# A recommender tower's pair products: products inside groups packed into 53 quads, MLP steps in batches of one tile, one look-up group fewer

**Trace summary.** How to read it: one execution, slowest core, us unless ns; L and a number is a source line. 1 busy time by engine, 2 the same in 40 slices (tenths; PEclk the granted TensorE clock), 3 DMA queues, 4 the chain that set the end, 5 groups by cost and what they waited for, 6 DMA issues and landing times.

```text
span 1171.1 us, 11082 instructions
## 1 busy us (share of the span) xinstructions
PE 756.2 (65%) x4752; PEld 197.9 (17%) x4752; DVE 581.6 (50%) x576; ACT 69.4 (6%) x85; POOL 444.3 (38%) x471
## 2 busy tenths in 40 slices
PE   2221092555567782967668862677786596999999
PEld 0000020111111120211112210111121121222223
DVE  3000181655557761545546651444465595777750
ACT  3000010000000000001001000000011000000001
POOL 6777227353454045453254164555531505000000
PEclk9555596788879895978789895888898798999999
DMA  8000130010000100001000100001010000000000
GB/s 307 13 13 13 41 121 13 6 45 7 8 10 8 39 8 10 7 10 43 5 10 7 41 11 8 10 9 45 10 44 4 10 2 9 1 1 1 1 1 0
DMA packets 18777, 27.89 MB, mean 24 GB/s; under 512 B 8420, under 2 KB 15972, under 8 KB 17064
## 3 DMA queue, kind: packets, MB, share of 16 engines
q0 software_dynamic: 14848, 7.63, 4.4%
q1 hardware_dynamic: 2432, 13.57, 3.2%
q10 hardware_dynamic: 1448, 5.98, 1.4%
HBM read 27.14 MB, written 0.01 MB: 23 GB/s over the span
## 4 chain that ended last, share of the span: by engine, by line
PE 42%; another core or an unknown queue 33%; DVE 15%; issue 8%; ACT 1%; DMA 1%; ACTq 0%; DVEq 0%; SPq 0%
PE tps L470 18%; DVE prods L449 13%; PE zps L492 10%; PE mlp_ps L536 7%; PE mlp_ps L519 4%; PE tps L536 2%; DVE hot L394 1%; DMA ids<-in_hot_ids 1%; ACT h1s L304 0%; PE zps L479 0%; ACT ids L316 0%; DVE eT L406 0%; ACT zs L297 0%; ACTq L348 0%
## 5 line engine op out<-in xcount | busy, mean ns | idle before, releaser
L449 DVE TENSOR_TENSOR prods<-tps,eT 128x1024 f32<-128x1024 f32 (+1 forms) x440 | 498.8, 1170 | 422.1 <-remote 246.8
L284 POOL DMA_INDIRECT rows<-in_table,idx x464 | 443.6, 956 | 544.1 <-DVE eT L406 386.8
L470 PE MATMUL tps<-eT,weights 32*128 32x512 f32 x1680 | 278.5, 708 | 231.1 <-DVE prods L449 140.5
L492 PE MATMUL zps<-prods,select 128*32 128x512 f32 x1680 | 255.5, 654 | 14.3 <-ACT zs L297 13.8
L519 PE MATMUL mlp_ps<-hot,parts 128*32 128x512 bf16 x1056 | 98.4, 419 | 134.1 <-issue 86.0
L470 PEld LDWEIGHTS tps<-eT,weights 32*128 32x128 f32 x1680 | 75.3, 201 | 416.1 <-DVE prods L449 256.4
L394 DVE TENSOR_SCALAR hot<-ids,code 128x2048 bf16<-128x2048 int16 x88 | 63.2, 755 | 119.8 <-remote 112.8
L536 PE MATMUL mlp_ps<-zs,w1s 128*128 128x512 f32 x182 | 98.0, 651 | 31.7 <-ACT h1s L304 25.6
L492 PEld LDWEIGHTS zps<-prods,select 128*32 128x32 f32 x1680 | 36.0, 111 | 203.9 <-issue 102.6
L519 PEld LDWEIGHTS mlp_ps<-hot,parts 128*32 128x32 bf16 x1056 | 34.3, 103 | 211.1 <-issue 133.5
L536 PEld LDWEIGHTS mlp_ps<-zs,w1s 128*128 128x128 f32 x182 | 31.3, 196 | 97.7 <-issue 68.0
(11 more groups left out here) (26 smaller groups left out, 42.5 us busy)
## 6 DMA issues: line engine op xcount, KB each, us to landing
ids<-in_hot_ids SPq DMA_DIRECT2D x10, 1024.0 KB
rows<-in_table,idx POOLq DMA_INDIRECT x464
w1s<-in_w ACTq DMA_DIRECT2D x1, 1792.0 KB, 7.3
zs<-in_hot_table SPq DMA_DIRECT2D x3, 512.0 KB, 7.9
weights<-in_wt ACTq DMA_DIRECT2D x1, 1216.0 KB
zs<-in_hot_ids SPq DMA_DIRECT2D x1, 1024.0 KB
weights<-in_wt ACTq DMA_DIRECT2D x1, 960.0 KB
weights<-in_wt ACTq DMA_DIRECT2D x1, 704.0 KB
```

The source lines that it names most:

```text
L284: pool.indirect_dma_start(rows[:, k % ROW_SLOTS, m * EMB:(m + 1) * EMB], None, table, bass.IndirectOffsetOnAxis(ap=idx[:, g, t, m:m + 1], ...
L449: dve.tensor_tensor(prods[:, at % PROD_SLOTS, there[0]:there[-1] + 1, :], tps[:, pair, there[0] % 2:there[-1] % 2 + 1, :], eT[:, (t * GROU ...
L470: last = pe.matmul(tps[:, (2 * at + half) % PAIR_BANKS, r % 2, :], weights[part, n, :], eT[part, (t * GROUPS + g) % ET_SLOTS, :], start=Tr ...
L492: last = pe.matmul(zps[EMB * r:EMB * (r + 1), :], select[:, off:off + EMB], prods[:, at % PROD_SLOTS, r, :], start=kt < KT - 1 and n == fi ...
```

**Timings so far.**

| what | us |
|---|---|
| median of 3 runs | 1173.61 (1171.38 to 1179.51) |
| the profiled execution | 1172.9 |
| its span | 1171.1 |
| TensorE matmuls busy in it | 756.2 |
| VectorE busy | 581.6 |
| GpSimd busy | 444.3 |
| ScalarE busy | 69.4 |
| mean granted TensorE clock | 0.831 |

**Reference program.**

```python
def _L0_rec_ref(embeddings, W):
    vi = embeddings[:, _I_IDX, :]                 # 780 pairs of 40 fields
    vj = embeddings[:, _J_IDX, :]
    return jnp.einsum('bke,kef,bkf->bk', vi, W, vj)
...
# 2048 rows, 40 tables of 1000 to 125000 rows x 32, dense_ctx (2048, 16)
e = jnp.stack([tbl_0[ids[:, 0]], tbl_1[ids[:, 1]], ..., tbl_39[ids[:, 39]]], axis=1)
z = _L0_rec_ref(e, L0_rec_W)                      # (2048, 780)
h = jnp.concatenate([z, dense_ctx], axis=1)       # (2048, 796)
h = jnp.maximum(h @ W_top1 + b_top1, 0.0)         # 512
h = jnp.maximum(h @ W_top2 + b_top2, 0.0)         # 256
y = h @ W_top3
return y
```

**Patch.**

- The products inside groups are packed: those of groups 0 and 1 into two quads (of 4 and 2 rows), those of each further four groups into three full quads. A chunk has 53 quads for 55. The rows of one half of a quad may now belong to different groups, and VectorE then multiplies them in two instructions of one row each for one of two rows. The packed quads stand behind the quads of their last group; the full quads keep their order.
- TensorE works in cycles of two quads: first products of quad n, sum of n-1, first products of n+1, sum of n, then the sides. Sums run one quad behind.
- MLP steps are laid out in batches of two or three of one output tile, at most one batch in a cycle unless the cycle is empty of others.
- Look-ups serve 3, 3, 2, 2 groups of the chunks for 3, 3, 2, 3: 10 groups are looked up and 30 gathered.
- At the start the SyncE queue loads the first part of the table ahead of the first ids and carries the weights as well (before, ScalarE's queue did); the last three loads of weights wait until the first eight one-hot units are made; ScalarE rounds the first table part ahead of shortening the ids; the first two units are made from the 32-bit ids; four units of the third look-up are made and used around the first quad.

```diff
--- before.py
+++ after.py
@@ -21,25 +21,76 @@
...
 PER_KT = EMB // Q
-KT = -(-QUADS // PER_KT)
 DENSE_ROW = Q * (PER_KT - 1)
 M1, M2 = HID1 // PART, HID2 // PART
+def plan_quads():
+    def inside(g, rs):
+        others = [q for q in range(Q) if q not in rs]
+        return [(r, (g, g, tuple(sorted(rs[at + 1:] + others)))) for at, r in enumerate(rs)]
+    def packed(a, b, c, d):
+        a, b, c, d = inside(a, [0, 1, 2]), inside(b, [3, 0, 1]), inside(c, [2, 3, 0]), inside(d, [1, 2, 3])
+        return [dict(a + b[:1]), dict(b[1:] + c[:2]), dict(c[2:] + d)]
+    quads = []
+    for g in range(1, GROUPS):
+        quads += [{r: (g, c, tuple(range(Q))) for r in range(Q)} for c in range(g)]
+        if g == 1:
+            a, b = inside(0, [0, 1, 2]), inside(1, [2, 3, 0])
+            quads += [dict(a[:2] + b[:2]), dict(a[2:] + b[2:])]
+        elif (g - 1) % Q == 0:
+            quads += packed(*range(g - Q + 1, g + 1))
+    return quads
+QUAD = plan_quads()
+QUADS = len(QUAD)
+TOTAL = CHUNKS * QUADS
+KT = -(-QUADS // PER_KT)
+assert QUADS % PER_KT < PER_KT and sum(len(qs) for quad in QUAD for _, _, qs in quad.values()) == PAIRS
+def groups_of(n):
+    return {g for entry in QUAD[n].values() for g in entry[:2]}
+def first_quad(g):
+    return next(n for n in range(QUADS) if g in groups_of(n))
+def last_quad(g):
+    return [n for n in range(QUADS) if g in groups_of(n)][-1]
+def halves_of(n):
+    halves = []
+    for half in range(2):
+        there = [(r, QUAD[n][r][1]) for r in (2 * half, 2 * half + 1) if r in QUAD[n]]
+        if len(there) == 2 and there[0][1] == there[1][1]:
+            halves.append([(there[0][1], there[0][0], there[1][0])])
+        else:
+            halves.append([(c, r, r) for r, c in there])
+    assert all(halves)
+    return halves
 
 
 ROW_SLOTS, ET_SLOTS, PROD_SLOTS = 6, 13, 3
 PAIR_BANKS = 3
 TRANSPOSE_AHEAD = 2
-SUMS_BEHIND = 2
 
 LOADS = [(0, 3), (3, 10), (10, 21), (21, 36), (36, QUADS)]
 
 
...
 LAYERS = [(KT, M1), (M1, M2), (M2, 1)]
@@ -58,7 +109,7 @@
 HOT_FIELDS = [0, 2, 4, 7, 8, 11, 13, 18, 20, 23, 26, 31]
 PERM = HOT_FIELDS + [f for f in range(FIELDS) if f not in HOT_FIELDS]
 HOT_GROUPS = len(HOT_FIELDS) // Q
-HOT_COUNT = (3, 3, 2, 3)
+HOT_COUNT = (3, 3, 2, 2)
 HOTS = [(t, g) for t in range(CHUNKS) for g in range(HOT_COUNT[t])]
 GATHERED = [(t, g) for t in range(CHUNKS) for g in range(HOT_COUNT[t], GROUPS)]
 
@@ -66,60 +117,62 @@
 HOT_SLOTS = 4
 
 
-def quad(n):
-    g = max(g for g in range(GROUPS) if g * (g + 1) // 2 <= n)
-    return g, n - g * (g + 1) // 2
-def quad_of(g, c):
-    return g * (g + 1) // 2 + c
+def batches(steps):
+    tiles = {}
+    for step in steps:
+        tiles.setdefault(step[1:4], []).append(step)
+    cut = []
+    for tile in tiles.values():
+        starts = list(range(0, len(tile) - 1, 2))
+        cut += [tile[a:b] for a, b in zip(starts, starts[1:] + [len(tile)])]
+    return cut
 
 
 def plan_sides():
 
 
-    sides = {(t, n): [] for t in range(CHUNKS) for n in range(QUADS)}
+    sides = {at: [] for at in range(0, TOTAL, 2)}
     for u in range(UNITS):
-        sides[0, u // 3].append(("hot", 2, u))
+        if u >= HOT_SLOTS:
+            sides[0].append(("hot", 2, u))
     for t in range(CHUNKS):
-        mlp = [("mlp",) + step for step in MLP_STEPS] if t > 0 else []
-        ahead = [[("hot", h, u) for u in range(UNITS)] for h, (t_, _) in enumerate(HOTS) if t_ == t + 1]
+        mlp = [("mlp", t - 1) + step for step in MLP_STEPS] if t > 0 else []
+        ahead = [[[("hot", h, u)] for u in range(UNITS)] for h, (t_, _) in enumerate(HOTS) if t_ == t + 1]
         first = LAYERS[0][0] * LAYERS[0][1]
-        work = mlp[:first] + sum(ahead[:1], []) + mlp[first:] + sum(ahead[1:], [])
-        costs = [SIDE_COST[item[0]] for item in work]
-        a, b = SIDE_QUADS[t > 0]
+        work = batches(mlp[:first]) + sum(ahead[:1], []) + batches(mlp[first:]) + sum(ahead[1:], [])
+        costs = [sum(SIDE_COST[item[0]] for item in block) for block in work]
+        a, b = (t * QUADS + n for n in SIDE_QUADS[t > 0])
+        cycles = [at for at in sides if a <= at < b]
         done = 0
-        for n in range(a, b, SIDE_STEP):
-            share = sum(costs) * min(1.0, (n + SIDE_STEP - a) / (b - a))
-            while done < len(work) and (sum(costs[:done + 1]) <= share + 1e-6 or n + SIDE_STEP >= b):
-                sides[t, n].append(work[done])
+        for cycle, at in enumerate(cycles):
+            share = sum(costs) * (cycle + 1) / len(cycles)
+            while done < len(work) and sum(costs[:done]) + costs[done] / 2 <= share:
+                if sides[at] and work[done][0][0] == "mlp":
+                    break
+                sides[at] += work[done]
                 done += 1
         assert done == len(work)
     return sides
 
 
 
-SIDE_COST = {"mlp": 0.9, "hot": 0.7}
-SIDE_QUADS = [(12, 54), (3, 53)]
-SIDE_STEP = 2
+SIDE_COST = {"mlp": 0.9, "hot": 0.82}
+SIDE_QUADS = [(8, QUADS - 1), (3, QUADS - 1)]
 SIDES = plan_sides()
 
 
...
 def wait(engine, semaphore, count):
...
@@ -230,13 +278,15 @@
 
             if k >= ET_SLOTS:
                 t, g = divmod(k - ET_SLOTS, GROUPS)
-                engine.wait_ge(multiplied, 2 * (t * QUADS + quad_of(GROUPS - 1, g) + 1))
-        def group_there(engine, t, g):
-            if g < HOT_COUNT[t]:
-                engine.wait_ge(hot_drained, hots_until(t, g))
-            else:
-                engine.wait_ge(transposed, gathered_until(t, g))
+                engine.wait_ge(multiplied, 2 * (t * QUADS + last_quad(g) + 1))
+        def groups_there(engine, t, n):
+            for g in sorted(groups_of(n)):
+                if first_quad(g) == n and g < HOT_COUNT[t]:
+                    engine.wait_ge(hot_drained, hots_until(t, g))
+                elif first_quad(g) == n:
+                    engine.wait_ge(transposed, gathered_until(t, g))
 
         block = ctx.enter_context(nc.Block())
 
@@ -252,20 +302,34 @@
                 wait(sp, reduced, (t - 1) * QUADS + PER_KT * (KT - 1) + 1)
                 sp.dma_start(dense_s[:, :], dense[:, t * CHUNK:(t + 1) * CHUNK]).then_inc(dense_loaded, 16)
 
+            def load_weights(a, b):
+                for (from_, to), loaded in list(zip(LOADS, w_loaded))[a:b]:
+                    sp.dma_start(weights[:, from_:to, :], wt[:, from_:to, :]).then_inc(loaded, 16)
+            def load_table(g):
+                sp.dma_start(raw_parts[g], hot_table[:, g]).then_inc(hot_table_loaded[g], 16)
             sp.dma_start(idx[:], ids).then_inc(ids_loaded, 16)
             sp.dma_start(base[:], bases).then_inc(ids_loaded, 16)
+            load_table(0)
             load_ids(0)
-            sp.dma_start(raw_parts[0], hot_table[:, 0]).then_inc(hot_table_loaded[0], 16)
+            load_table(1)
             load_ids(1)
-            for g in range(1, HOT_GROUPS):
-                sp.dma_start(raw_parts[g], hot_table[:, g]).then_inc(hot_table_loaded[g], 16)
+            load_weights(0, 1)
+            load_table(2)
+            load_weights(1, 2)
             for t in range(CHUNKS):
-                load_dense(t)
                 for h in range(2, len(HOTS)):
                     if max(0, HOTS[h][0] - 1) == t:
 
-                        sp.wait_ge(ids_short, h if h > 2 else 1)
+                        if h == 2:
+                            sp.wait_ge(hot_made, UNITS)
+                        else:
+                            sp.wait_ge(ids_short, h)
                         load_ids(h)
+                    if h == 2 and t == 0:
+                        load_weights(2, len(LOADS))
+                load_dense(t)
 
         @block.gpsimd
         def _(pool):
@@ -329,46 +393,39 @@
                 slot_free(act, t * GROUPS + g)
                 act.activation(eT[:, (t * GROUPS + g) % ET_SLOTS, :], mlp_ps[:, :], ACT.Copy).then_inc(hot_drained, 1)
 
-            def load_weights(a, b):
-                for (from_, to), loaded in list(zip(LOADS, w_loaded))[a:b]:
-                    act.dma_start(weights[:, from_:to, :], wt[:, from_:to, :]).then_inc(loaded, 16)
-            load_weights(0, 1)
+            round_part(0, 0)
+            round_part(0, 1)
             shorten(0)
-            round_part(0, 0)
-            load_weights(1, 2)
+            round_part(1, 0)
             shorten(1)
-            round_part(1, 0)
-            round_part(0, 1)
-            load_weights(2, len(LOADS))
             round_part(1, 1)
-            round_part(2, 0)
-            round_part(2, 1)
             for dst, src in ((w1s, w1), (w2s, w2), (w3s, w3), (b1s, b1), (b2s, b2)):
                 act.dma_start(dst[:], src).then_inc(mlp_loaded, 16)
             drain_hot(0)
+            round_part(2, 0)
             shorten(2)
             drain_hot(1)
+            round_part(2, 1)
 
             act.wait_ge(remainder, HOT_GROUPS * (PARTS_OF - 1))
...
@@ -386,16 +443,19 @@
                 dve.tensor_tensor(dst, raw_parts[g], parts[:, g, part, :], ALU.subtract).then_inc(remainder, 1)
 
```

(164 more changed lines are left out.)

5 lines of the change are left out of this document (removed).

**Forecast.** It took gather stops and, between bursts of chunks 1 to 3, TensorE as limits. Savings of 13 + 9 - 14 + 3 + 4 = 15 us gave about 1159 us, range 1130 to 1186.

**After the run.** Change in run time: +2.6%.

| | us | ratio to the kernel before, same set of runs |
|---|---|---|
| kernel before | 1172.94 (1163.31 to 1179.51) | |
| changed kernel | 1200.84 (1195.54 to 1212.57) | 1.0258 (1.0212 to 1.0303) |
| both again in another set of runs (experiment 5) | 1152.46 and 1169.51 | 1.0173 (1.0121 to 1.0225) |

The change is slower by about 2%. The ratios and their 95% intervals are worked out from the single fast runs, so they are not exact quotients of the medians.

The account below looks back on a forecast made before the run.

Parts of the forecast that it names:

- gathers stop the other engines: Start and later bursts: GpSimd gathers beyond about ten microseconds nearly stop other engines; each 16-gather burst costs 10 to 15 us.
- one burst more costs 14 us, one look-up less frees 9 us: Extra burst at chunk 3's start gives back 10 to 18 us, summed as 14; one look-up less frees 9 us of TensorE.
- the way to a slower kernel: Sums make TensorE wait, 212 quads at 0.15 us (32 us), burst costs 20 us: about 1190 us; slower by over 1%, chance 0.14.
- two quads fewer are worth 4.4 us a chunk, 13 us: Packing in TensorE-bound chunks 1 to 3: two quads fewer save 4.4 us each, 13 us over three; chunk 0 unchanged.
- batches and sums one quad behind save 0 to 5 us: TensorE's order of work: batches of one MLP tile and sums one quad behind save 0 to 5 us, summed as 3.
- The rival that I held against the gathers: TensorE's new order, cycles of two quads with sums one behind, costs the time; set up after the result, no chance given.
- the earlier start saves 2 to 5 us: Kernel start: the earlier table load and first units save 2 to 5 us, summed as 4.
- the change leaves the runs of gathers alone but for one group more: Start and later bursts: the gather stops stay as they were, except that 30 groups are gathered for 29.

Follow-up runs that it names:

- experiment 5: Changed kernel rerun unaltered as a control against the kernel before, on one chip beside two variants: 1169.51 us for 1152.46, ratio 1.0173 (1.0121 to 1.0225).

**Why the prediction was wrong.**

I had forecast 1159 us, 1.2% less than the 1173.61 us measured first, with 1186 us as the upper bound. The changed kernel took 1200.84 us for 1172.94 us, 2.6% more by the ratio of single runs, and 1.7% more in a second set of runs.

**The main cause is the thirtieth gathered group.** With one look-up group given to the gathers as the only change, the old kernel took 1169.63 us for 1152.46 us, 1.3% (0.9 to 1.7) more; with that part alone undone, the changed kernel went from 1.7 or 2.6% above the kernel before to 0.6% (0.2 to 1.0) above it. In the new order of work, two variants that differ in this group alone took 1194.68 and 1172.36 us in one set of runs, 1.8% apart. The group's 16 gathers follow on another burst at the start of chunk 3. Chunk 3 took 192.7 to 193.9 us in the six traces with this run of 32 gathers, and 172.8 to 175.1 us in the four with a run of 16, whatever the set of runs, the order of quads and that of the sums (the kernel with its bursts cut is left out): 18 to 21 us, the whole length of a burst.

**Step: gathers stop the other engines.** The prediction's first step, that a run of gathers beyond ten microseconds nearly stops TensorE and VectorE, was right, and it set the outcome. In the changed kernel TensorE was busy 9.18 us of the first ten of its last run of gathers and 0.00 us of the fourth ten. With GpSimd paused in the middle of each burst of 16, and the same gathers made, the changed kernel took 1088.46 us in a single run, where the kernel before has 1153.87 (1143.69 to 1163.94).

**Step: one burst more costs 14 us, one look-up less frees 9 us.** This is the term that failed. I took 14 us from a single burst, whose first ten microseconds are free, although I had placed the new one behind another; a second burst in one run has no free part and cost 18 to 21 us. And the 9 us are TensorE's busy time in a chunk whose length is made of waits as well. What the exchange cost was 15 us net in the old order of work (1.3% of 1152) and 21 us in the new (1.8% of 1167), and not 5. I had named a full 20 us as part of the way to a slower kernel, which had a chance of 0.14. That sum does not follow its own condition: with 20 us for the burst and nothing for the sums it gives 1200 us and not 1190. That 1200 is near the measured time is luck, as its larger term, 32 us for waits of the sums, is not what the runs show.

**Step: two quads fewer are worth 4.4 us a chunk, 13 us.** In the one chunk where it can be seen by itself, chunk 3, packing and the new cycles together brought 175.1 us down to 172.8 to 173.4 us with a run of 16 gathers, and 193.6 us to 192.7 to 193.9 us with one of 32: 0 to 2 us and not 4.4. VectorE's products stayed as they were, 440 in 497.9 us for 498.8 us, as I had said; counting TensorE as the only limit of these stretches was too simple: from 1060 to 1160 us of the changed kernel, with no gathers, TensorE was busy 91.81 us and VectorE 77.10, neither full.

**Step: batches and sums one quad behind save 0 to 5 us.** No saving shows, and a wait came: TensorE's sums stood for the products for 26.5 us in 11 places, 0.5 us before. What it costs is open. With eleven groups looked up the kernel is at 1.0056 of the old one with sums one behind and at 1.0023 with two, and the intervals overlap; with ten it is at 1.0258 and 1.0173 with one and at 1.0110 (1.0028 to 1.0192) with two. The rival that I held against the gathers, the new order as the main cause, falls all the same, because the old order pays the 1.3% as well.

**Step: the earlier start saves 2 to 5 us.** Too small at first. The second run of gathers began at 145.0 to 159.2 us in all traces with the new start, for 167.4 and 167.7 us with the old one. Of this lead, 1 to 23 us were left when chunk 1 began (at 387.1 to 409.5 us, for 410.1 in both old traces; the kernel with its bursts cut is left out).

**Step: the change leaves the runs of gathers alone but for one group more.** This failed too, and what it cost stays open. With the thirtieth group undone, start and packing should still have shown a gain, and the kernel is level or 0.6% slower. The changed kernel and the old one, both with ten groups looked up and in one set of runs, show where it goes: the changed one is 18 us ahead when chunk 1 begins, and loses 19.2 us in chunk 2 (287.7 us for 268.5 us) at the same busy time. Packing moved the transpose of group 4 forward from quad 8 to quad 6, which joins three bursts into one run of 48 gathers, 59.6 us long, with 41 us without a product. I held that to be the cause; holding the transposes back split the run, and the kernel stayed at 1.0057 with eleven groups looked up and 1.0237 with ten. And with sums two quads behind chunk 2 took 282.4 us with the run of 48 whole, less than in any other trace with the new start and whole bursts. So the joined run is at most part of it. The batches of MLP steps and the pairing of quads were not tried apart.

The Trainium skill bears on what kind of stop this is. "SBUF — State Buffer", section "SBUF: two separate sides", says that among the engines only the pair of ports shared by VectorE and GpSimd is contended, and that TensorE never waits there. The traces fit a cause other than a port. A product that does run inside the stop takes its usual 1.22 us. And TensorE is held where it waits for no product: in the first run of gathers of the kernel before, its look-ups come one at a time, each with an idle time ahead of it that the profile puts down to no wait ("issue"):

```profile
42.23 0.58 PE L519 MATMUL mlp_ps<-hot,parts 128*32 128x512 bf16 x1 [2.22 <-issue]
44.33 0.59 PE L519 MATMUL mlp_ps<-hot,parts 128*32 128x512 bf16 x1 [1.51 <-issue]
46.44 0.58 PE L519 MATMUL mlp_ps<-hot,parts 128*32 128x512 bf16 x1 [1.52 <-issue]
```

What holds back the issuing is not shown by any run here.

The Trainium skill's page "TensorE: Matmul & The Clock Gate", section "What's actually happening", states that the array falls to half clock after idling; here the granted clock reads 0.50 in the last ten microseconds of the run of 32, where TensorE does nothing, and the four matmuls of a quad, 1.14 us before the stop, take 2.09 us when the work comes back, so each stop is also paid a little behind its end.

**What to carry to other kernels.**

When an engine's activity stops others, count its uninterrupted runs and not only its sum: here twenty microseconds added to a run that was already long cost 18 to 21, while runs of ten microseconds left TensorE busy 7.91 to 9.11 us of 10. Before a look-up is traded for a gather, or a transpose moved forward by two quads, write down which slots it frees and whether the next burst then follows without a pause. A term priced by an engine's busy time, as the two quads were, can come out at less than half in a stretch in which no engine is full.

**What the runs showed of the hardware that I had not expected.**

- Runs of 8 indirect gathers (10 us) leave at most 5.6 us from the begin of one product to that of the next; runs of 16 (20 us) up to 13.9 us, of 32 up to 25 us, in one kernel.
- The stop sets in by degrees. Over the 166 runs of 16 in the eleven traces, TensorE is busy about 0.9 of the time in the first six microseconds, 0.6 at 10 to 12 us, 0.2 to 0.4 at 14 to 24 us, and 0.9 again from 24 us, some 4 us behind the last gather.
- In the stop VectorE has no slower products, only hardly any: 41 us of idle time between two in the run of 48, with products of 1.22 us. TensorE's are slower by its clock alone as far as the traces show (2.09 us for 1.14 at a granted clock of 0.50).
- A pause of GpSimd of 5.5 us between two runs of 8 was enough for TensorE to be busy 9.11 us of 10 in the second.
- The median of one kernel differed by 1.8% between sets of runs (1172.94, 1153.87, 1152.46 and 1167.31 us; the second and the last on a chip of the same number, so it need not be the chip). The ratio of two kernels was 1.0258 in one set and 1.0173 in another, with intervals that just overlap.
